# The head of a vision block: zero products, halved first loads, four patch buffers, and weight loads from another queue

## What was changed

The first patch tile and the convolution weights are loaded in two halves each, and the first convolution waits for each half as it comes to it. Four patch buffers are used; the two new ones lie in the tiles HT, which the common expert writes from step 17 on. Position rows come in four parts; the third part and patch tile 3 are issued once the first convolution is done. The load of patch tile s+2, not s, is issued in step s. ScalarE issues the Q, K, V weights, once patch tile 1 has landed. TensorE multiplies zeros five times before the first convolution, and once ahead of the first turn.

```diff
--- before.py
+++ after.py
@@ -35,7 +35,7 @@
 EPS = 1e-5
 GROUPS = (TOKENS + (EXPERTS - 1) * (P - 1)) // P
 ROW = D + 2
-ROW_PARTS = ((0, 2), (2, 8), (8, TILES))
+ROW_PARTS = ((0, 2), (2, 4), (4, 8), (8, TILES))
 BASES_FIRST = 12
 
 
@@ -181,7 +181,8 @@
             assert marks[0] <= ARENA_COLS, marks
             return ARENA[:, a:a + n]
 
-        PT = [cut(KC * P) for _ in range(2)]
+
+        PT = [cut(KC * P) for _ in range(2)] + [h[:, :] for h in HT]
         CW = cut(KC * D)
         WQKV = [cut(3 * D) for _ in range(2)]
         XN = [cut(D) for _ in range(2)]
@@ -247,14 +248,14 @@
             return half(up_banks, 1) if t % 2 and t + PROJECT_AT < UP_AT else qk_bank
 
         consts_in = sem("consts_in")
-        pos_in = [sem(f"pos_in{i}") for i in range(3)]
+        pos_in = [sem(f"pos_in{i}") for i in range(len(ROW_PARTS))]
         gains_in = sem("gains_in")
-        conv_w_in = sem("conv_w_in")
+        first_in = [sem(f"first_in{i}") for i in range(2)]
         qkv_w_in = sem("qkv_w_in")
         mixer_w_in = sem("mixer_w_in")
         common_w_in = sem("common_w_in")
         expert_w_in = sem("expert_w_in")
-        patch_in = [sem(f"patch_in{i}") for i in range(2)]
+        patch_in = [sem(f"patch_in{i}") for i in range(len(PT))]
         gains_ready = sem("gains_ready")
         set_up = sem("set_up")
         cleared = sem("cleared")
@@ -340,23 +341,28 @@
                 t0, t1 = ROW_PARTS[part]
                 sp.dma_start(H[:, t0 * D:t1 * D], pos[:, t0 * D:t1 * D]).then_inc(pos_in[part], 16)
 
-            sp.dma_start(PT[0], patches[0]).then_inc(patch_in[0], 16)
-            sp.dma_start(CW, conv_w).then_inc(conv_w_in, 16)
-            sp.dma_start(CB[:], conv_b).then_inc(pos_in[0], 16)
-            load_rows(0)
+
+            for g in range(2):
+                part = slice(g * KC // 2 * P, (g + 1) * KC // 2 * P)
+                sp.dma_start(PT[0][:, part], patches[0][:, part]).then_inc(first_in[g], 16)
+                part = slice(g * KC // 2 * D, (g + 1) * KC // 2 * D)
+                sp.dma_start(CW[:, part], conv_w[:, part]).then_inc(first_in[g], 16)
+                if g == 0:
+                    sp.dma_start(CB[:], conv_b).then_inc(pos_in[0], 16)
+                    load_rows(0)
             sp.dma_start(PT[1], patches[1]).then_inc(patch_in[1], 16)
             sp.dma_start(CST[:], consts).then_inc(consts_in, 16)
-            for rows, n in ((slice(0, P), P), (slice(P, D + 1), DB + 1)):
-                w = WQKV[rows.start // P][0:n]
-                sp.dma_start(w[:, 0:D], w_qkv[rows, 0:D]).then_inc(qkv_w_in, 16)
-                sp.dma_start(w[:, D:D + P], w_qkv[rows, D + DB:2 * D]).then_inc(qkv_w_in, 16)
-                sp.dma_start(w[:, D + P:2 * D], w_qkv[rows, D:D + DB]).then_inc(qkv_w_in, 16)
-                sp.dma_start(w[:, 2 * D:3 * D], w_qkv[rows, 2 * D:3 * D]).then_inc(qkv_w_in, 16)
+            sp.dma_start(PT[2], patches[2]).then_inc(patch_in[2], 16)
             load_rows(1)
 
+            sp.wait_ge(conv_done, 1)
+            load_rows(2)
+            sp.dma_start(PT[3], patches[3]).then_inc(patch_in[3], 16)
+
             def load_patch(t):
-                sp.wait_ge(conv_done, t - 1)
-                sp.dma_start(PT[t % 2], patches[t]).then_inc(patch_in[t % 2], 16)
+                slot = t % len(PT)
+                sp.wait_ge(conv_done, t - len(PT) + 1)
+                sp.dma_start(PT[slot], patches[t]).then_inc(patch_in[slot], 16)
 
             def store_v(t):
                 sp.wait_ge(v_copied, t + 1)
@@ -402,12 +408,12 @@
 
             for s in range(STEPS):
                 if s == 3:
-                    load_rows(2)
+                    load_rows(3)
                     load_gains()
                 if s == 6:
                     load_mixer()
-                if 2 <= s < TILES:
-                    load_patch(s)
+                if len(PT) <= s + 2 < TILES:
+                    load_patch(s + 2)
                 kv, k2, ke = at_step(s, PROJECT_AT + 2, TILES), at_step(s, SPREAD_AT + 2, FOURS), at_step(s, 9, EXPERTS)
                 if kv is not None:
                     store_v(kv)
@@ -468,17 +474,24 @@
             ident = const("ident")
 
             def conv(t):
-                if t == 0:
-                    pe.wait_ge(conv_w_in, 16)
-                pe.wait_ge(patch_in[t % 2], 16 * (t // 2 + 1))
+                slot = t % len(PT)
+                if t >= 1:
+                    pe.wait_ge(patch_in[slot], 16 * (t // len(PT) + (slot > 0)))
                 if t >= 1:
                     pe.wait_ge(h_added, t)
                 if placed_before(WO_PLACE, t):
                     pe.wait_ge(h2_added, placed_before(WO_PLACE, t))
                 for c in range(KC):
-                    last = pe.matmul(conv_bank[:, 0:D], PT[t % 2][:, c * P:c * P + P], CW[:, c * D:c * D + D],
+                    if t == 0 and c % (KC // 2) == 0:
+                        pe.wait_ge(first_in[c // (KC // 2)], 32)
+                    last = pe.matmul(conv_bank[:, 0:D], PT[slot][:, c * P:c * P + P], CW[:, c * D:c * D + D],
                                      start=c == 0, stop=c == KC - 1)
                 last.then_inc(conv_done, 1)
+
+            def multiply_zeros(times):
+
+                for _ in range(times):
+                    pe.matmul(turn_bank[:, 0:D], ZERO[:, 0:P], ZERO[:, 0:D], start=True, stop=True)
 
             def transpose_tile(src, dst):
                 pe.transpose(dst[:, 0:P], src[:, 0:P], ident)
@@ -657,6 +670,8 @@
                 if ky is not None:
                     transpose_xn2(ky)
 
+            pe.wait_ge(zeroed, 2)
+            multiply_zeros(5)
             for s in range(LATE_AT):
                 kc, kx, kp, kq = (at_step(s, a, TILES) for a in (0, XT_AT, PROJECT_AT, QKT_AT))
                 ks, kv = at_step(s, SCORE_AT, FOURS), at_step(s, WEIGH_AT, FOURS)
@@ -668,6 +683,8 @@
                     common_down(kd)
                 if kr is not None:
                     route(kr)
+                if kx == 0:
+                    multiply_zeros(1)
                 if kx is not None:
                     transpose_xn(kx)
                 if kp is not None:
@@ -785,6 +802,13 @@
                                               bias=b1[:, bias:bias + 1])
                     last.then_inc(gelu_done, 1)
 
+            act.wait_ge(patch_in[1], 16)
+            for rows, n in ((slice(0, P), P), (slice(P, D + 1), DB + 1)):
+                w = WQKV[rows.start // P][0:n]
+                act.dma_start(w[:, 0:D], w_qkv[rows, 0:D]).then_inc(qkv_w_in, 16)
+                act.dma_start(w[:, D:D + P], w_qkv[rows, D + DB:2 * D]).then_inc(qkv_w_in, 16)
+                act.dma_start(w[:, D + P:2 * D], w_qkv[rows, D:D + DB]).then_inc(qkv_w_in, 16)
+                act.dma_start(w[:, 2 * D:3 * D], w_qkv[rows, 2 * D:3 * D]).then_inc(qkv_w_in, 16)
             for s in range(STEPS):
                 kx, kp, kq = (at_step(s, a, TILES) for a in (XT_AT, PROJECT_AT, QKT_AT))
                 ks, kv = at_step(s, SCORE_AT, FOURS), at_step(s, WEIGH_AT, FOURS)
@@ -1215,7 +1239,7 @@
                     spread(kk)
                 t = 2 * s + 2
                 if t < TILES:
-                    for part in (1, 2):
+                    for part in range(1, len(ROW_PARTS)):
                         if t == ROW_PARTS[part][0]:
                             pool.wait_ge(pos_in[part], 16)
                     add_bias(t, t + 2)
```

## The computation

```python
patches = lax.conv_general_dilated(pixel_values, conv_w, window_strides=(16, 16), padding='VALID', ...)
h = embeddings + conv_b + pos_emb[None, :, :]
...
h = h + attention(layernorm(h), Wq, Wk, bk, Wv, bv, gq, gk, Wo, bo)
...
h = h + ffn(layernorm(h), Ws, bs, W1, b1, W2, b2)     # router, common expert 0 and the chosen expert
return h
```

## Baseline

| | |
|---|---|
| time, median of 3 runs (lowest, highest) | 374.06 us (371.49, 374.18) |
| time of the profiled execution | 370.74 us |
| its span | 368.9 us |
| TensorE (PE) busy | 348.1 us, 94% |
| VectorE (DVE), ScalarE (ACT), GpSimd (POOL) busy | 171.6, 159.2, 175.0 us |
| matmuls of the convolution (L479) | 40.9 us, 216 instructions |
| share of the ending chain on TensorE, on DMA | 87%, 3% |
| mean granted clock of TensorE | 0.99 |

### One profiled run, no edit

One profiled execution on the slowest core, in us unless ns is written; L12 is line 12 of the kernel. 1 busy time (PEld: TensorE's weight loads), 2 busy tenths in 40 slices (PEclk: granted clock), 3 DMA queues, 4 the chain that ended last, 5 costly groups with the idle time before them and its releaser, 6 DMA issues.

```text
span 368.9 us, 9462 instructions
## 1 busy us (share of the span) xinstructions
PE 348.1 (94%) x3275; PEld 322.1 (87%) x3275; DVE 171.6 (47%) x517; ACT 159.2 (43%) x507; POOL 175.0 (47%) x234
## 2 busy tenths in 40 slices
PE   4889999999999999998889999999999999999992
PEld 4678798899999999988879999999999999999991
DVE  3566778888888864654423475212121111111121
ACT  1122232333333357576634533445754444555430
POOL 1567797977776765343121037700133333333334
PEclk9999999999999999999989999999999999999997
DMA  8825476899655311101000018751877767677310
GB/s 269 280 91 149 137 224 180 262 211 292 176 174 175 135 48 49 36 16 38 0 2 0 3 37 272 227 117 48 231 202 182 171 162 196 156 175 169 77 19 0
DMA packets 39591, 49.70 MB, mean 135 GB/s; under 512 B 9788, under 2 KB 31305, under 8 KB 39545
## 3 DMA queue, kind: packets, MB, share of 16 engines
q1 hardware_dynamic: 34521, 43.39, 40.2%
q0 software_dynamic: 5024, 5.72, 8.4%
HBM read 39.84 MB, written 10.27 MB: 136 GB/s over the span
## 4 chain that ended last, share of the span: by engine, by line
PE 87%; DMA 3%; ACT 3%; DVE 2%; issue 1%; SPq 1%; POOL 1%; POOLq 1%; DVEq 0%
PE up_banks L592 12%; PE conv_bank L479 9%; PE up_banks L600 7%; PE score_banks L609 7%; PE conv_bank L609 7%; PE score_banks L542 7%; PE qk_bank L609 6%; PE score_banks L592 4%; PE vo_bank L558 4%; PE turn_bank L484 2%; DMA ARENA<-in_patches 2%; PE score_banks L600 2%; PE turn_bank L502 2%; PE qk_bank L520 2%; PE qk_bank L521 2%; PE conv_bank L570 1%
## 5 line engine op out<-in xcount | busy, mean ns | idle before, releaser
L1241 POOL DMA_INDIRECT out<-ARENA,SLOT_ROWS x25 | 38.6, 1546 | 85.8 <-DVE ARENA L1140 54.2
L479 PE MATMUL conv_bank<-ARENA 128*128 128x192 f32 x216 | 40.9, 341 | 8.0 <-DMA ARENA<-in_conv_w 5.3
L784 ACT ACTIVATE HT<-up_banks,B1T 128x128 f32<-128x128 f32 x108 | 29.8, 375 | 39.5 <-PE up_banks L600 39.5
L479 PEld LDWEIGHTS conv_bank<-ARENA 128*128 128x128 f32 x216 | 36.4, 198 | 9.5 <-DMA ARENA<-in_conv_w 5.3
L1193 POOL TENSOR_TENSOR ARENA<-ARENA,R 108x768 f32<-108x768 f32 x16 | 23.9, 1495 | 38.5 <-DVE R L915 38.4
L1138 DVE TENSOR_TENSOR ARENA<-conv_bank,B 128x192 f32<-128x192 f32 x13 | 4.6, 358 | 68.8 <-PE conv_bank L609 68.8
L592 PE MATMUL up_banks<-XN2T,W 128*128 128x128 f32 x216 | 28.3, 283 | 3.0 <-DVE QK L961 3.0
L592 PEld LDWEIGHTS up_banks<-XN2T,W 128*128 128x128 f32 x216 | 27.0, 197 | 3.9 <-DVE QK L961 3.9
L609 PE MATMUL score_banks<-W,HT 128*128 128x192 f32 x156 | 28.6, 333 | 0.3 <-issue 0.3
L1181 POOL TENSOR_TENSOR ARENA<-QK,GM 128x432 f32<-128x432 f32 x32 | 28.8, 921 | 0.0
L1231 POOL DMA_INDIRECT packed_tokens<-XN,SLOT x18 | 17.8, 991 | 22.0 <-DVE SLOT L1044 16.8
(11 more groups left out here) (168 smaller groups left out, 783.3 us busy)
## 6 DMA issues: line engine op xcount, KB each, us to landing
ARENA<-in_w SPq DMA_DIRECT2D x25, 384.0 KB, 3.2
ARENA<-in_patches SPq DMA_DIRECT2D x18, 384.0 KB, 3.3
ARENA<-v_rows SPq DMA_DIRECT2D x48, 108.0 KB
W<-in_w SPq DMA_DIRECT2D x9, 576.0 KB, 6.1
ARENA<-in_w_rest SPq DMA_DIRECT2D x50, 96.0 KB, 3.7
packed_tokens<-ZERO POOLq DMA_DIRECT2D x1, 2425.0 KB, 16.3
ARENA<-packed_tokens SPq DMA_DIRECT2D x25, 97.0 KB, 3.5
v_rows<-ARENA SPq DMA_DIRECT2D x18, 96.0 KB, 2.1
```

Of the source, the lines that this page charges most:

```text
L479: last = pe.matmul(conv_bank[:, 0:D], PT[t % 2][:, c * P:c * P + P], CW[:, c * D:c * D + D], start=c == 0, stop=c == KC - 1)
L784: last = act.activation(h[:, to:to + P], half(banks, g)[:, c * P:c * P + P], ACT.Gelu, bias=b1[:, bias:bias + 1])
L1241: pool.indirect_dma_start(out, bass.IndirectOffsetOnAxis(ap=SLOT_ROWS[:, 2 * n + 1:2 * n + 2].bitcast(I32), axis=0), YR[n % RING], None, b ...
```

## A guess before measuring

TensorE was taken to set the pace in the first seven or so steps, with gaps from the head's loads. Gains of 2.2 + 2.1 - 0.6, about 3.7 us, gave 370.3 us, range 367.5 to 372.8.

## Timing with the edit

The edit cost 1.3% of the run time.

The changed kernel takes 375.97 us (median of 20 runs, 372.8 to 378.52), the kernel before 370.48 us (median of 20 runs, 368.99 to 374.18). The ratio is 1.0131, with a 95% interval from 1.0106 to 1.0156: the kernel became slower, by 1.3%. Ratios leave out runs that lie over 1.5% above the fastest of the same kernel, so a median over all runs can lie higher than its ratio suggests. The profiled execution took 376.84 us (span 375.0 us) against 370.74 us (368.9 us).

A forecast was written before the change was run, and what follows sets the result against it.

The forecast's parts named there:

- The first tile ends at 7.3 us: First convolution tile: second half lands near 6.2 us, so the tile ends at 7.3 instead of 9.56 us, gaining 2.2 us.
- The waits for patches go: TensorE's three waits for patches in the head, 2.1 us together, should go with four buffers.
- The move of the weights costs 0.6 us: Ahead of the first projection: ScalarE issues eight weight loads from 7.3 to 11 us, landing takes 3 more; 0.6 us wait.
- The first projection would be ready at about 13.3 us: First projection in the head: it would be ready at about 13.3 us, then wait 0.6 us for its weights.
- The way to the other side: Q, K, V weights share DMA engines with 2 MB, land at 17 us or later: 374.5 us; over 1% slower: 0.04.
- Only the start is cold: First tile ran at half speed; five zero products, about 3.5 us, fill the time before it, then chunks take 1.1 us.

## Looking back

### Why the prediction was wrong

The main cause of the slowdown is that the Q, K, V weights, moved to ScalarE's queue, shared the DMA engines with patches and position rows that SyncE issued meanwhile. The last of their eight pieces was issued at 12.88 us and they were in at 21.7 us; TensorE waited 2.7 us before the first projection and then did it, and most of the next convolution, at 1.2 GHz. One added wait, which holds 1.8 MB of those SyncE loads back until the weights are in, brought them in by 15.03 us and the kernel from 375.97 to 369.60 us, with everything else of the change in place. With the weights issued by SyncE again the kernel took 370.47 us.

- *The first tile ends at 7.3 us, a gain of 2.2 us.* Wrong in sign. Its first half ran as forecast, behind the zeros and done by 5.6 us. The tile ended at 10.80 us, 1.25 us later than before, since the second half was in only at 8.51 us and not at 6.2. The estimate counted what is issued ahead of that half, 1.28 MB with the half itself; by 8.5 us the engines had moved 1.88 MB, so loads issued behind it went through with it. With the first tile loaded whole and the weights issued by SyncE, the tile's data were in at 5.56 us, it ended at 7.78 us, and the kernel took 367.79 us.
- *The waits for patches go, a gain of 2.1 us.* Right: no such wait is left in the profile after.
- *The move of the weights costs 0.6 us* (0.7 by its own figures). This term failed, and by most. It took the last issue for done at 11 us and a landing of 3 us behind it; the last piece was issued at 12.88 us, as the second patch tile was in only at 9.5 us, and its landing took 8.8 us. By the trace this cost 2.7 us of wait, 2.1 us in the projection and 1.2 us in the fourth tile, 5.9 us together; the added wait gave back 6.4 us of time.
- *The first projection would be ready at about 13.3 us.* No kernel came near. Its data other than the weights were there at 19.57 us in the changed kernel. With the first tile whole and the weights issued by SyncE it started at 15.96 us, against 16.19 us before, though the first tile ended 1.8 us earlier: it hung on GpSimd, which has a part in normalising the second tile but first adds the bias to position rows that landed at 12.09 us. So a gain in the first tile does not pass on in full.
- *The way to the other side* was named rightly: weights that share the engines with 2 MB and land at 17 us or later. Its price, the whole gain of 3.7 us and no more, and its weight, 4 in 100 for a slowdown over 1%, were too low, as it counted a wait and not what follows a wait.
- *The starting point.* The forecast of 370.3 us is a gain of 3.7 us from 374.06 us, the median of three runs of the kernel before; over twenty runs that kernel has 370.48 us. A right gain would have come out near 366.8 us, below the forecast's range.
- *Only the start is cold.* The prediction counted on the full clock from the first tile on. Two gaps of 2.9 and 2.7 us each ended in a granted clock of 0.50, from about 7.9 to 14.7 us and from about 21.5 to 28.3 us. With zero products in both gaps and no load moved, the granted clock did not fall, and the fifth tile started 4.2 us earlier in the trace; 3.2 us of them lie behind the start of the projection and are the clock's. Still, the time of that kernel, 373.44 us over four runs, is too uncertain to give this a price in time. Gaps of 1.4 and 1.8 us, in the kernel with the weights on SyncE's queue again, were followed by no fall. The Trainium skill, "TensorE: Matmul & The Clock Gate", Part 1, says that "the default state is throttled, and activity releases the throttle"; the windows of this trace agree, with 0.50 behind each gap and 1.00 again after work from 8.5 to 14.7 us and from 21.8 to 28.3 us.

That a second queue brings no bandwidth of its own is also stated by the Trainium skill, "DMA: Bandwidth & Descriptors", section "Issuing engines are not separate DMA queues": issuing from several engines saves only the issue time. The runs agree: the weights were in at 15.03 us with the large loads held back and at 21.7 us beside them, with their last piece issued from ScalarE's queue at 13.03 and 12.88 us.

The split of the first tile and the move of the weights feed each other. With neither, the kernel had a ratio of 0.9949 to the kernel before. The split alone, on top of that, cost 0.8% (370.47 us); both together cost 1.8%. The move alone had no fixed price: five runs took 368.53 to 371.86 us and five 374.49 to 376.35 us. The split brings patch 1 in at 9.5 instead of 7.4 us, and ScalarE issues the weights only behind patch 1. Not settled is how the second half would land without the large loads behind it; that was not tried.

### What to carry to other kernels

A small urgent load needs the DMA engines to itself: here moving it to another queue did not give it that, and an explicit wait ahead of the bulky loads did. Count a gap of TensorE of two to three microseconds at the start as the gap plus several microseconds of work at half pace behind it. A load split in two need not be in earlier: here the last part, issued behind other loads and with large ones following, was in 2 to 3 us later than the load issued whole; which of the two counts was not tried.

### What the runs showed of the hardware

- Transfers of one queue do not land one after another in full. The first patch tile and weights, 983 KB issued whole, were in at 5.2 to 5.6 us in four kernels; issued in halves with 295 KB between, the last part was in at 7.3 to 8.6 us in four, and in the changed kernel 1.88 MB had been moved by then, of which 1.28 MB had been issued up to that part.
- The record of the granted clock begins where the full pace begins, and ahead of its first entry the profile prints 1.00. In the kernel before the first entry is at 9.75 us, and its first tile took 4.22 us for what took 2.19 us one tile later; with the weights alone moved to ScalarE's queue it is at 14.76 us, and the first two tiles took 4.21 and 4.18 us. So a 1.00 ahead of the first entry says nothing of the pace.
- Five zero products from 1.09 to about 4.6 us brought the full pace at very different times. The first entries of the six kernels that have them are at 4.27, 4.45, 5.22, 5.74, 6.78 and 9.60 us. In the last one a gap of 0.86 us followed the zeros and the first tile took 4.21 us; in the first one the gap was 1.03 us and the tile took 2.22 us.
